# Graph-attention edge stage on TensorE: softmax links moved four steps earlier, score expansion spread between the steps

### What does this kernel compute?

```python
e = el[src] + er[dst]                       # 8 heads
e = jnp.where(e >= 0, e, NEG_SLOPE * e)
e_max = jax.ops.segment_max(e, dst, num_segments=N)
exp_e = jnp.exp(e - e_max[dst])
denom = jax.ops.segment_sum(exp_e, dst, num_segments=N)
msg = feat_v[src] * (exp_e / jnp.maximum(denom[dst], 1e-16))[:, :, None]
rst = jax.ops.segment_sum(msg, dst, num_segments=N)
```

### Which lines change?

TensorE's link answers come after steps 1, 3, 5 and 8 instead of 5, 7, 9 and 12, the factors after 13 instead of 11. The expansion of chunk c+2 goes into bank 7 and is cut into eight pairs, behind steps 2, 4, 6, 7, 9, 10, 11, 12; its first pair waits for `e_lin` (the scores of c+1 read) instead of `e_sub`. The factors go into `prep`, behind the three other regions. VectorE keeps the places of its links, but `factored` and `rescaled` come after step 3, `turned_hot` after 4, and its one-hots have four places of four. ScalarE's `factor` comes after snapshot 4 and `weights` after 7, followed by the loads of the chunk three ahead. The two tables are one table of 32-bit words. GpSimd waits once for each pair of gathers, on the later step. The lines below are the diff with unchanged parts cut.

```diff
...
 PREP, DUMMY = 4, 5
+BETWEEN = (2, 4, 6, 7, 9, 10, 11, 12)
+FIRST = 64
+CHUNK_TOP = FIRST * 2 ** U - 1
+assert NT <= FIRST and CHUNK_TOP < 2 ** 24
 
...
 
-def chunks(eng, body, places, ahead):
+def chunks(eng, body, places, ahead, left=1):
 
...
         body(c, c, 0, places(c, ahead + 1))
-    with eng.Fori(1, NCH // 2 - 1) as i:
+    with eng.Fori(1, NCH // 2 - left) as i:
         own = places(i * 2, ahead + 2)
...
             body(i * 2 + j, j, i, own[j:j + ahead + 1])
-    for c in range(NCH - 2, NCH):
+    for c in range(NCH - 2 * left, NCH):
         body(c, c % 2, c // 2, places(c, ahead + 1))
...
 
-    return eng.snap((bits >> i) & 1, min_val=0, max_val=1)
+    return eng.snap((bits >> (i + FIRST.bit_length() - 1)) & 1, min_val=0, max_val=1)
 
...
         tile_tab = at(o, 32, dt=U16); o += 32
-        first_tab = at(o, NCH // 2 + 1, dt=U16); o += NCH // 2 + 1
-        turn_tab = at(o, NCH // 2 + 1, dt=U16); o += NCH // 2 + 1
+        chunk_tab = at(o, NCH + 2, dt=I32); o += NCH + 2
         room_tab = at(o, ST // 2, dt=U16); o += ST // 2
...
         vg = at(o, 2 * U, DH); o += 2 * U * DH
-        hot = at(o, 2, V, P); o += 2 * V * P
+        hot = at(o, U // V, V, P); o += U * P
         fin = at(o, 6 * DH); o += 6 * DH
...
         key_sum = [bank[3], bank[6]]
-        prep = bank[PREP]
+        prep, spread = bank[PREP], bank[7][:, 0:U * 3 * H]
         sems = {}
...
 
-            return list(zip(looked_up(engine, first_tab, c, n, NT - 1), looked_up(engine, turn_tab, c, n, 2 ** U - 1)))
+            words = looked_up(engine, chunk_tab, c, n, CHUNK_TOP)
+            return [((word & (FIRST - 1)).with_bounds(min_val=0, max_val=NT - 1), word) for word in words]
 
...
                 for i in range(U):
-                    if later(c, 2):
-                        apart(pool, s("step_mm"), c * U + (i + 1 - 2 * U))
+                    if later(c, 2) and i % 2 == 0:
+                        apart(pool, s("step_mm"), c * U + (i + 2 - 2 * U))
                     pool.indirect_dma_start(vg[:, j % 2 * U + i, :], None, v_table,
...
                 more = not (isinstance(c, int) and c == NCH - 1)
-                if not (isinstance(c, int) and c >= NCH - 2):
-                    chunk_in(c + 2, b)
                 rooms = looked_up(ENGINE.Activation, room_tab, c * U, U, DUMMY * D)
...
                         continue
-                    if i == 8:
+                    if i == 4:
                         factor(c + 1)
-                    elif i == 11:
+                    elif i == 7:
                         weights(c + 1, 1 - b)
+                        if not (isinstance(c, int) and c >= NCH - 3):
+                            chunk_in(c + 3, 1 - b)
             act.wait_ge(s("tables_in"), 32)
...
             weights(0, 0)
-            chunks(act, chunk, lambda c, n: (None,) * n, 0)
+            chunk_in(2, 0)
+            chunks(act, chunk, lambda c, n: (None,) * n, 0, 2)
 
...
             step_of(dve.tensor_reduce(bits, in_chunks[1], AX.X, ALU.add))
-            dve.tensor_copy(turn_tab[0:1, 0:NCH], bits)
-            dve.memset(turn_tab[0:1, NCH:NCH + 2], 0)
-            dve.tensor_copy(first_tab[0:1, 0:NCH], d_r[:, 0:ST:U])
-            dve.memset(first_tab[0:1, NCH:NCH + 2], 0)
+            dve.scalar_tensor_tensor(chunk_tab[0:1, 0:NCH], bits, float(FIRST), d_r[:, 0:ST:U], ALU.mult, ALU.add)
+            dve.memset(chunk_tab[0:1, NCH:NCH + 2], 0)
             dve.wait_ge(s("start_mm"), 1)
...
                 dve.wait_ge(s("er_mm"), c + 1)
-                link_b(dve.tensor_reduce(e_buf, prep[:, 0:U * 3 * H].rearrange("p (s i h) -> p s h i", s=U, i=3), AX.X, ALU.add), c, 0)
+                link_b(dve.tensor_reduce(e_buf, spread.rearrange("p (s i h) -> p s h i", s=U, i=3), AX.X, ALU.add), c, 0)
                 dve.wait_ge(s(f"rows_in{b}"), 16 * U * (r + 1))
...
                     apart(dve, s("rescaled"), c - 1)
-                dve.tensor_scalar(r_all[:], bank[7][:, 0:H], 1.0, None, ALU.add).then_inc(s("r_sum"), 1)
+                dve.tensor_scalar(r_all[:], prep[:, 3 * P:3 * P + H], 1.0, None, ALU.add).then_inc(s("r_sum"), 1)
 
...
             def found(t, i):
-                wait_past(dve, s("step_mm"), t, V + 1)
-                dve.tensor_tensor(hot[:, i // V % 2], col_no[:].unsqueeze(1).broadcast_to([P, V, P]),
+                wait_past(dve, s("step_mm"), t, U - V + 1)
+                dve.tensor_tensor(hot[:, i // V], col_no[:].unsqueeze(1).broadcast_to([P, V, P]),
                                   dst_local[:, bass.ds(t, V)].unsqueeze(2).broadcast_to([P, V, P]), ALU.is_equal)
...
                     step(i, b)
-                    if i == 1 and later(c, 1):
+                    if i == 3 and later(c, 1):
+                        factored(c)
                         rescaled(c, room_of(dve, own[0][0]))
...
                         continue
-                    if i == 5:
+                    if i == 4 and not (isinstance(c, int) and c == NCH - 2):
+                        turned_hot(c + 2, b, r + 1)
+                    elif i == 5:
                         scored(c + 1, n, q)
...
                         shifted(c + 1, n)
-                    elif i == 14:
-                        factored(c + 1)
-                    elif i == 15 and not (isinstance(c, int) and c == NCH - 2):
-                        turned_hot(c + 2, b, r + 1)
             dve.wait_ge(s("mx_out"), NT)
...
 
-            def expanded(c, d, bits):
-                pe.wait_ge(s("hot_t"), c + 1)
-                wait_past(pe, s("e_sub"), c, 1)
-                for i in range(U):
-                    last = product(prep[:, i * 3 * H:(i + 1) * 3 * H],
+            def expanded(c, first, n, d, bits):
+                if first == 0:
+                    pe.wait_ge(s("hot_t"), c + 1)
+                    wait_past(pe, s("e_lin"), c, 1)
+                for i in range(first, first + n):
+                    last = product(spread[:, i * 3 * H:(i + 1) * 3 * H],
                                    [(hot_t[:, i * P:(i + 1) * P], er_flat[:, bass.ds(d * (3 * H), 3 * H)])])
...
                         d = next_tile(pe, d, turn_of(pe, bits, i))
-                last.then_inc(s("er_mm"), 1)
+                if first + n == U:
+                    last.then_inc(s("er_mm"), 1)
+                return d
 
...
                 pe.wait_ge(s("fac_in"), c + 1)
-                product(bank[7][:, 0:H], [(hot_first[:], diag[:])]).then_inc(s("rb_mm"), 1)
+                pe.wait_ge(s("e_sub"), c + 1)
+                product(prep[:, 3 * P:3 * P + H], [(hot_first[:], diag[:])]).then_inc(s("rb_mm"), 1)
 
...
                 for h in range(2):
-                    last = pe.matmul(ps[:, bass.ds(acc + h * D, HALF)], hot[:, i // V % 2, i % V, :],
+                    last = pe.matmul(ps[:, bass.ds(acc + h * D, HALF)], hot[:, i // V, i % V, :],
                                      vg[:, b * U + i, h * HALF:(h + 1) * HALF], start=False, stop=False)
...
                 d, bits = own[0]
+                d2 = own[2][0] if len(own) > 2 else None
                 base = room_of(pe, d)
...
                         continue
-                    if i == 5:
+                    if i == 1:
                         turned_e(c + 1)
-                    elif i == 7:
+                    elif i == 3:
                         gathered_ends(c + 1)
-                    elif i == 9:
+                    elif i == 5:
                         spread_ends(c + 1)
-                    elif i == 11:
+                    elif i == 8:
+                        turned_max(c + 1)
+                    elif i == 13:
                         factors(c + 1)
-                    elif i == 12:
-                        turned_max(c + 1)
+                    elif i in BETWEEN and ahead:
+                        d2 = expanded(c + 2, BETWEEN.index(i) * 2, 2, d2, own[2][1])
                 if more:
                     empty(room_of(pe, d), False, True).then_inc(s("acc_shut"), 1)
-                if ahead:
-                    expanded(c + 2, *own[2])
+                if ahead and 2 * len(BETWEEN) < U:
+                    expanded(c + 2, 2 * len(BETWEEN), U - 2 * len(BETWEEN), d2, own[2][1])
             pe.wait_ge(s("mx_out"), NT)
...
             begun = chunk_places(ENGINE.PE, 0, 2)
-            expanded(0, *begun[0])
+            expanded(0, 0, U, *begun[0])
             turned_e(0)
...
             turned_max(0)
-            expanded(1, *begun[1])
+            expanded(1, 0, U, *begun[1])
             empty(0, True, False)
...
             pe.wait_ge(*past("fin_st", 16 * (NT - 2)))
```

### Where does the old version spend its time?

One profiled execution on the slowest core, in us unless ns is written; L12 is line 12 of the kernel. 1 busy time (PEld: TensorE's weight loads), 2 busy tenths in 40 slices (PEclk: granted clock), 3 DMA queues, 4 the chain that ended last, 5 costly groups with the idle time before them and its releaser, 6 DMA issues. The chain is left out here.

```text
span 3557.1 us, 53428 instructions
## 1 busy us (share of the span) xinstructions
PE 2479.9 (70%) x11245; PEld 1849.4 (52%) x11246; DVE 1828.7 (51%) x3907; ACT 911.4 (26%) x1917; POOL 1295.9 (36%) x1406
## 2 busy tenths in 40 slices
PE   3999997666777777777877777878333337999500
PEld 3777775224555555555555555555233326888400
DVE  5444444785555555555565555556353333444433
ACT  0111111002332332232233223323443323333100
POOL 0000002103555555554555445553143352222244
PEclk8999998997777888887788778888555558999755
DMA  3122224554555555554555556553655644444576
GB/s 113 56 73 67 67 67 131 198 165 129 151 151 142 162 159 150 147 170 140 160 163 164 154 149 176 163 155 106 209 128 132 128 89 119 146 144 147 165 250 227
DMA packets 238266, 507.93 MB, mean 143 GB/s; under 512 B 50320, under 2 KB 76432, under 8 KB 238208
## 3 DMA queue, kind: packets, MB, share of 16 engines
q0 software_dynamic: 85936, 274.85, 27.4%
q1 hardware_dynamic: 134752, 196.94, 18.6%
q10 hardware_dynamic: 17520, 35.44, 3.4%
HBM read 394.73 MB, written 112.37 MB: 143 GB/s over the span
## 5 line engine op out<-in xcount | busy, mean ns | idle before, releaser
L637 POOL DMA_INDIRECT arena<-v_table,idx x832 | 867.4, 1043 | 961.5 <-PE ps L1563 794.0
L1563 PE MATMUL ps<-arena 128*128 128x260 f32 x3328 | 983.6, 450 | 181.4 <-DVE arena L1180 177.0
L1563 PEld LDWEIGHTS ps<-arena 128*128 128x128 f32 x3328 | 713.1, 225 | 379.7 <-issue 252.6
L770 ACT ACTIVATE arena<-ps x832 | 502.7, 604 | 1157.1 <-PE ps L1563 1070.1
L1386 PE MATMUL ps<-arena 128*128 (+4 forms) x1994 | 485.6, 334 | 196.8 <-DMA arena<-q_table 75.1
L1180 DVE TENSOR_TENSOR arena<-arena 128x512 f32<-128x512 f32 x832 | 539.3, 684 | 0.0
L1386 PEld LDWEIGHTS ps<-arena 128*128 128x128 f32 (+1 forms) x1994 | 291.3, 191 | 367.0 <-issue 264.1
L1391 PE MATMUL ps<-ident,arena 128*128 128x128 f32 x1128 | 213.4, 307 | 326.7 <-DVE arena L1259 263.1
L1391 PEld LDWEIGHTS ps<-ident,arena 128*128 128x128 f32 x1128 | 150.6, 159 | 348.2 <-DVE arena L1259 268.1
L1133 DVE TENSOR_TENSOR_SCAN arena<-arena,ps 128x128 f32<-128x128 f32 x52 | 21.9, 421 | 409.1 <-PE ps L1533 409.1
L677 POOL DMA_INDIRECT arena<-xn_table,e_idx x105 | 99.2, 945 | 282.6 <-PE ps L1391 263.9
(11 more groups left out here) (271 smaller groups left out, 3475.4 us busy)
## 6 DMA issues: line engine op xcount, KB each, us to landing
y_table<-arena SPq DMA_DIRECT2D x105, 256.0 KB, 2.5
arena<-local_table ACTq DMA_DIRECT2D x52, 512.0 KB, 3.8
arena<-in_x SPq DMA_DIRECT2D x98, 256.0 KB, 2.8
arena<-v_table,idx POOLq DMA_INDIRECT x832
v_table<-arena SPq DMA_DIRECT2D x49, 260.0 KB, 3.0
agg<-arena SPq DMA_DIRECT2D x49, 260.0 KB
arena<-agg SPq DMA_DIRECT2D x49, 260.0 KB, 5.2
x_mix<-arena SPq DMA_DIRECT2D x49, 256.0 KB, 2.7
```

The costliest lines, as they stand in the source:

```text
L637: pool.indirect_dma_start(vg[:, j % 2 * U + i, :], None, v_table, bass.IndirectOffsetOnAxis(ap=idx[:, j, i:i + 1], axis=0))\
L770: act.activation(halves(fin[:, bass.ds(room, DH)], HALF), halves(ps[:, bass.ds(room, 2 * D)], D)[:, :, 0:HALF], ACT.Copy).then_inc(s("act_ ...
L1563: last = pe.matmul(ps[:, bass.ds(acc + h * D, HALF)], hot[:, i // V % 2, i % V, :], vg[:, b * U + i, h * HALF:(h + 1) * HALF], start=False ...
```

### What were the times without the change?

| | |
|---|---|
| median of 3 runs | 3558.59 us (3553.12 to 3562.03) |
| the profiled execution's own time | 3558.98 us |
| its span, first to last instruction | 3557.1 us |
| mean granted TensorE clock, share of full | 0.803 |
| busy: TensorE matmul, VectorE, ScalarE, GpSimd | 70%, 51%, 26%, 36% |
| edge stage, about | 823 to 2498 us |

### What was predicted before the run?

A loop of expansion, six TensorE steps, VectorE's links and last steps bounded the 32.5 us chunk. New chunk: 6.5 + 14.6 + 5.3 + 1.4 + 1.1, plus 0.1, 29.0 us; 3.5 saved times 50 is 174, giving 3385 us, range 3310 to 3475.

### Faster or slower?

New time over old: 0.9483, so faster.

The changed kernel takes **3367.11 us** (median of 8 runs, 3365.38 to 3379.05) against 3556.33 for the kernel before, a ratio of **0.9483** with a 95% interval of 0.9464 to 0.9501. That is 189 us less. The forecast was 3385 us, 174 less, with a range of 3310 to 3475, and the result lies in that range. The profiled execution took 3364.18 us, its span is 3362.0.

What follows compares the result with a forecast made beforehand.

Steps and rivals of the forecast that it cites:

- both idle stretches: TensorE at chunk start: about 1.1 us until VectorE corrects the accumulator, some 2 us before the first answer.
- The first answer: TensorE's transpose needing the next chunk's score: possible 6.5 us after step 15's last matmul (T), after the last two gathers.
- the rest of the chunk: TensorE from first answer on: 14 steps 14.6 us, expansion 5.3, link products 1.4, tile change 1.1, half-clock records 0.1.
- the slower rival: Half clock through spread steps 2 to 15: 35.6 us a chunk, 155 us slower, 3714 us; chance 0.08.
- a few records at half clock: TensorE matmul records behind the idle stretch running at half clock: 0.1 us a chunk.
- the forecast's 1.71: A TensorE step with an expansion pair: 1.04 + 0.67 = 1.71 us of sequencer, against 0.88 of matmuls at full clock.
- The step that checked whether VectorE keeps up: VectorE's work is 18.6 us a chunk, over 8 us to spare; ScalarE's exponential after snapshot 4 comes when VectorE is there.
- I cost both at nothing: ScalarE's DMA issues moved behind the score's exponential, and the snapshots behind them: no cost; uncovered they would delay `joined_max`.
- the row of 79 us: Kernel before, edge stage: VectorE waits 79 us for ScalarE's exponential.
- the loop: The old 32.5 us period: expansion, six steps on TensorE, the links on VectorE, the last steps.
- The rows' chain: Last two gathers wait for step 15, then rows land and are scored: first answer 6.5 us after it, bounds 4.5 and 8.
- the new wait: TensorE at chunk end, about 1.1 us for the accumulator's correction; table loads, median 0.76 us each, fit in at no cost.

Runs made afterwards that it cites:

- e1: Changed kernel, but GpSimd waits before each gather on that gather's own step, not once per pair: 3278.57 us, 0.924 of the kernel before.
- e5: Changed kernel with answers behind steps 4, 6, 8, 11, six expansion pairs, four expansions behind the chunk's end, single gather waits: 3162.96 us, 0.8957 of the kernel before.
- e12: e5 with ScalarE's exponentials back behind snapshots 8 and 11, loads still behind the second: 3235.47 us, 0.9088 of the kernel before.
- e7: Changed kernel with one-hots in two places again, VectorE waiting for the step five back instead of thirteen: 3395.65 us, 0.9611 of the kernel before.
- e3: Changed kernel with TensorE's answers behind steps 5, 7, 9 and 12 again, expansion still spread: 3307.22 us, 0.932 of the kernel before.
- e2: Changed kernel with all 16 expansion matmuls in one block behind the chunk's last step, answers still early: 3360.8 us, 0.9467 of the kernel before.
- after: The changed kernel itself, with the whole change, against the kernel before: 3367.11 us, 0.9483.

### Why the prediction came out as it did

- **The new period.** 29.0 us was forecast, 28.74 measured. The sum was made for TensorE's path from the chunk's end on, and that path is what bounds the changed kernel: both idle stretches that it named and their releasers are in the profile, with 1.5 us (1.1 forecast) and 2.05 (some 2). That the sum came so close is in part luck, as its errors cancel. The first answer was set 0.5 us too early on the mean (T + 7.05), and the rest of the chunk 0.8 too long (21.7 against 22.5).
- **The clock.** I took the full level for the spread steps, although the Trainium skill (TensorE: Matmul & The Clock Gate, "A second HAM failure mode: psum-queue depth-cycling") tells of another kernel in which frequent micro-idles between groups of matmuls made the clock oscillate. The stage was granted 0.93, so the slower rival did not happen. The full clock was not held throughout either, and the 0.1 us for "a few records at half clock" was too little: in the chunk shown the clock was 0.50 from 1628 to 1634, with three steps of 2.1 us each, behind the wait for the score. If the missing 0.07 of the stage is half level, that is some 0.07 / 0.5 x 1482 / 51 = 4 us a chunk, an estimate. The fall stood behind the long wait and not behind frequent short pauses such as those micro-idles: the steps with pairs from 1638 to 1648, with pauses of 0.16 to 0.24 us, kept 1.00, and where e1 shortened the wait the stage had 0.98. Right behind the stretch at half clock a step with a pair took 1.01 us, and not the forecast's 1.71, which the later ones do take. That is part of what made the rest of the chunk shorter than forecast:

```profile
1636.01 1.12 PE L1569 MATMUL ps<-arena 128*128 128x260 f32 x4
1636.97 0.20 PE L1388 MATMUL ps<-arena 128*128 x2
1637.02 1.12 PE L1569 MATMUL ps<-arena 128*128 128x260 f32 x4
```

- **ScalarE's part failed.** The step that checked whether VectorE keeps up priced ScalarE's moves with "I cost both at nothing": it looked only for a loss. Taken alone in the kernel before it is the largest part that was measured, 115 us, and in e5 the exponentials' places are worth 47 (e12). Nor is the early exponential without a wait in the changed kernel: VectorE stands 55.6 us for it, 1.1 a chunk, where the forecast had it there in time. A sum of the new period gives the whole but does not say which edit brings it; the row of 79 us was in my own table and I gave the loop to the expansion.
- **The one-hots' places failed.** I cost them at nothing because the wait in front of L1186 was small before. Behind the rescaling after step 3 VectorE runs ahead over the chunk's end, and with two places it waits 240 us there (e7): 45 us of the time.
- **The early answers and the spread** I took as the loop's repair; at these places the answers cost 58 us (e3), since TensorE asks for a score that can't be there. The rows' chain was named as late next, but that paired waits, and not the chain itself, make 86 us of it, I did not see.
- **The table.** I saw the loads hidden in the new wait. Alone, in the kernel before, it is worth 15 us. TensorE's loads were to be halved and went from 106 to 77.

### What carries over to other kernels?

Sum the new period along the engine that will bound it to get the time, but price each edit by itself in the kernel before as well: here one number on an engine that is 26% busy was worth, in the kernel before, three fifths of what the whole change gains, and taking back both parts that name the change loses only a quarter of it, since they work against each other. On an in-order engine a tiny instruction that another engine waits for must not stand behind bulk work that runs late; look for it wherever a wait names a very short instruction as its releaser. And after a wait is gone, retune what was covered by it: waits that were free before (paired gathers) and questions that are now asked too early.

### What did the runs show of the hardware?

- In e2 against after TensorE's matmuls were busy 73 us more, at a granted clock of 0.87 instead of 0.93, and TensorE was idle 72 us less (1483 - 1267 against 1482 - 1194): the same total.
- GpSimd needs 0.3 us between two gathers that are ready. Where it stood idle, 0.78 to 0.80 us passed from the end of the step that released it to the gather's start (step 13 to 1617.40 and step 1 to 1625.12 in after, 1598.91 to 1599.69 in e1). At the chunk ends shown the last gather ended 1.4 us sooner behind the close with single waits.
